# Second norm on ScalarE, and lengths and norms spread by one wide transpose and four shuffles

**Trace summary.** How to read it: one execution, slowest core, us unless ns; L and a number is a source line. 1 busy time by engine, 2 the same in 40 slices (tenths; PEclk the granted TensorE clock), 3 DMA queues, 4 the chain that set the end, 5 groups by cost and what they waited for, 6 DMA issues and landing times.

```text
span 166.8 us, 2884 instructions; the slowest of 8 cores (165.5 to 166.8 us)
## 1 busy us (share of the span) xinstructions
PE 161.2 (97%) x1081; PEld 145.3 (87%) x1081; DVE 142.5 (85%) x371; ACT 85.4 (51%) x149; POOL 22.3 (13%) x40
## 2 busy tenths in 40 slices
PE   6999899999999999999999999999999999999993
PEld 6987688899988988999889889998899899997862
DVE  1869999789999999999999899969999997338983
ACT  4368927896987513362971435455125345441410
POOL 1300627141040013003000040000001300002000
PEclk9999999999999999999999999999999999999999
DMA  5897530540000030000003000000030000000015
GB/s 147 218 310 250 157 118 2 170 144 6 0 0 0 4 126 0 0 4 2 0 0 130 0 0 0 4 0 0 0 126 6 0 0 4 0 0 0 0 63 189
DMA packets 3324, 9.08 MB, mean 54 GB/s; under 512 B 496, under 2 KB 752, under 8 KB 3312
## 3 DMA queue, kind: packets, MB, share of 16 engines
q1 hardware_dynamic: 3168, 8.91, 16.7%
q10 hardware_dynamic: 144, 0.00, 0.0%
HBM read 6.82 MB, written 2.10 MB: 53 GB/s over the span
## 4 chain that ended last, share of the span: by engine, by line
PE 77%; DVE 9%; DMA 8%; ACT 2%; SPq 2%; issue 1%
PE bank L263 14%; PE bank L264 14%; PE bank L265 14%; DMA x<-in_w_fold 8%; PE bank L1119 7%; PE bank L1278 5%; PE bank L1287 4%; PE bank L1279 4%; PE bank L1245 4%; PE bank L1244 4%; PE bank L1146 1%; PE bank L1148 1%; DVE y_gram L845 1%; PE bank L1137 1%; DVE lang_grav L849 1%
## 5 line engine op out<-in xcount | busy, mean ns | idle before, releaser
L263 PE MATMUL bank<-ht_hi,w_lo 128*128 128x256 f32 x120 | 33.9, 283 | 0.0
L264 PE MATMUL bank<-ht_lo,w_hi 128*128 128x256 f32 x120 | 33.3, 277 | 0.0
L265 PE MATMUL bank<-ht_hi,w_hi 128*128 128x256 f32 x120 | 33.3, 277 | 0.0
L263 PEld LDWEIGHTS bank<-ht_hi,w_lo 128*128 128x128 f32 x120 | 22.6, 189 | 0.1
L264 PEld LDWEIGHTS bank<-ht_lo,w_hi 128*128 128x128 f32 x120 | 22.6, 188 | 0.1
L265 PEld LDWEIGHTS bank<-ht_hi,w_hi 128*128 128x128 f32 x120 | 22.5, 188 | 0.0
L545 ACT ACTIVATE z_hi<-bank 128x512 fp32r<-128x512 f32 x16 | 9.4, 587 | 12.1 <-PE bank L265 12.1
L1245 PE MATMUL bank<-z_half,z_hi 128*128 128x256 f32 x64 | 14.7, 276 | 0.0
L1244 PE MATMUL bank<-z_lo,z_hi 128*128 128x256 f32 x64 | 14.7, 276 | 0.0
L405 POOL TENSOR_TENSOR rstd<-var,minus_half 128x2 f32<-128x2 f32 x7 | 5.8, 823 | 62.0 <-DVE var L1052 61.8
L258 DVE TENSOR_TENSOR z_lo<-bank,z_hi 128x512 fp32r<-128x512 f32 x16 | 10.9, 684 | 3.2 <-ACT z_hi L545 3.1
(11 more groups left out here) (201 smaller groups left out, 412.0 us busy)
## 6 DMA issues: line engine op xcount, KB each, us to landing
xs<-in_x SPq DMA_DIRECT2D x3, 512.0 KB, 5.8
y_gram<-in_w_fold SPq DMA_DIRECT2D x2, 512.0 KB, 8.8
y_gram<-in_w_lang_t SPq DMA_DIRECT2D x2, 512.0 KB, 5.7
out_x<-x SPq DMA_DIRECT2D x2, 512.0 KB, 2.6
out_x<-x SPq DMA_DIRECT2D x3, 256.0 KB, 2.1
xs<-in_x SPq DMA_DIRECT2D x2, 256.0 KB, 3.2
lang_grav<-in_w_fold SPq DMA_DIRECT2D x1, 512.0 KB, 10.4
x<-in_w_fold SPq DMA_DIRECT2D x1, 512.0 KB, 12.6
```

Of the source, the lines that this page charges most:

```text
L263: nc.tensor.matmul(dst, lhs_lo, rhs_hi, start=(begins and n == 0), stop=False)
L264: nc.tensor.matmul(dst, lhs_hi, rhs_lo, start=False, stop=False)
L265: last = nc.tensor.matmul(dst, lhs_hi, rhs_hi, start=False, stop=(ends and n == len(pairs) - 1))
```

**Starting point.**

| | before |
|---|---|
| median of 3 runs | 168.68 us |
| profiled execution, its own time | 168.75 us |
| span of its slowest core | 166.8 us (cores 165.5 to 166.8) |
| TensorE busy | 161.2 us (97%) |
| VectorE busy | 142.5 us (85%) |
| ScalarE busy | 85.4 us (51%) |
| GpSimd busy | 22.3 us (13%) |

**Task.**

```python
h = relu(layernorm(x))                       # second norm: (x - mean) * rstd, over 512 nodes
z_l, z_g = h @ W_lang.T, h @ W_grav.T        # (256, 512) each, per batch
zn = z_l / norm(z_l)                         # needs 1 / length of every row
A_l = relu(zn @ zn.T) * not_eye
sq = sum(z_g * z_g)                          # squared norm of every row
A_g = exp(-(sq + sq.T - 2 * z_g @ z_g.T) / (2 * sigma**2)) * not_eye
K = w * row_stochastic(A_l * adj) + (1 - w) * row_stochastic(A_g * adj)
x = x + (K @ v) @ W_O.T
```

**Patch.** In turns 1 to 3 ScalarE makes the second norm as Relu(x * rstd + shift), where VectorE made (x - mean) * rstd; VectorE makes the shift, -mean * rstd. In turn 0 each engine still does one half. In the same turns GpSimd copies `cols` 32 times side by side into a 128x128 tile, TensorE transposes that tile once, and VectorE makes the four 128-column blocks of rows from the result with four shuffles into SBUF. Turn 4 keeps the four transposes.

```diff
+        wide_len = sb("wide_len", [P, P])
+        len_rows = sb("len_rows", [P, D])
-        shift2 = sb("shift2", [P, 1])
+        shift2 = sb("shift2", [P, CT])
@@ gpsimd
                                             ALU.pow).then_inc(cols_made, 1)
+                    if t != LAST_B:
+                        pool.wait_ge(cols_made, b_count)
+                        pool.wait_ge(sq_made[1], b_count)
+                        nc.gpsimd.tensor_copy(wide_len[:, :].rearrange("p (g n) -> p g n", n=DT),
+                                              cols[:].unsqueeze(1).to_broadcast([P, P // DT, DT])).then_inc(
+                            wide_len_made, 1)
@@ scalar
+                def second_norm(row_tiles):
+
+                    act.wait_ge(shift2_made, a_count)
+                    for ct in row_tiles:
+                        last = nc.scalar.activation(normed2[:, ct, :], x2[:, a % 2, ct, :], ACT.Relu,
+                                                    scale=rstd2[:, ct:ct + 1], bias=shift2[:, ct:ct + 1])
+                    last.then_inc(normed_made, 1)
...
+                if t == LAST_A:
+                    second_norm(range(CT))
                 if has_b and t != LAST_B:
                     for ct in range(CT):
                         if ct not in mixed_late(b):
                             mixed_copy(b, ct)
+                        if t < LAST_A and ct == 0:
+                            second_norm(range(CT))
@@ vector
                     dve.wait_ge(rstd2_made, a_count)
+                    nc.vector.scalar_tensor_tensor(out=shift2[:], in0=mv2[:, :, 0], scalar=-1.0, in1=rstd2[:],
+                                                   op0=ALU.mult, op1=ALU.mult).then_inc(shift2_made, 1)
                     if t == 0:
-                        nc.vector.scalar_tensor_tensor(out=shift2[:], in0=mv2[:, 1, 0:1], scalar=-1.0, in1=rstd2[:, 1:2],
-                                                       op0=ALU.mult, op1=ALU.mult).then_inc(shift2_made, 1)
-                    for ct in range(1 if t == 0 else CT):
-                        last = nc.vector.tensor_scalar(normed2[:, ct, :], x2[:, a % 2, ct, :], mv2[:, ct, 0:1],
-                                                       rstd2[:, ct:ct + 1], ALU.subtract, ALU.mult)
-                    last.then_inc(normed_made, 1)
-                    if t == 0:
+                        nc.vector.tensor_scalar(normed2[:, 0, :], x2[:, 0, 0, :], mv2[:, 0, 0:1], rstd2[:, 0:1],
+                                                ALU.subtract, ALU.mult).then_inc(normed_made, 1)
@@ vector, ahead of the distances
                     dve.wait_ge(rows_ready, b_count)
-                    rows = bank[:, rows_bank(b), :].rearrange("p (k c) -> p k c", k=2)
+                    if t == LAST_B:
+                        rows = bank[:, rows_bank(b), :].rearrange("p (k c) -> p k c", k=2)
+                    else:
+                        shuffle_rows(len_rows, bank[:, rows_bank(b), 0:P], len_rows_made)
+                        dve.wait_ge(len_rows_made, b_count)
+                        rows = len_rows[:, :].rearrange("p (k c) -> p k c", k=2)
@@ tensor
-                    pe.wait_ge(cols_made, b_count)
-                    pe.wait_ge(sq_made[1], b_count)
-                    spread(bank[:, rows_bank(b), :], cols, rows_ready)
+                    if t == LAST_B:
+                        pe.wait_ge(cols_made, b_count)
+                        pe.wait_ge(sq_made[1], b_count)
+                        spread(bank[:, rows_bank(b), :], cols, rows_ready)
+                    else:
+                        pe.wait_ge(wide_len_made, b_count)
+                        turned_rows(bank[:, rows_bank(b), 0:P], wide_len, rows_ready)
```

More of the change, by code:

```diff
@@ L235, in program @@
         cols_made = sem("cols_made")
+        wide_len_made = sem("wide_len_made")
         rows_ready = sem("rows_ready")
+        len_rows_made = sem("len_rows_made")
         relu_made = sem("relu_made")
@@ L684, in _ @@
                     fold_move((1,))
-                    act.wait_ge(shift2_made, 1)
-                    nc.scalar.activation(normed2[:, 1, :], x2[:, 0, 1, :], ACT.Relu, scale=rstd2[:, 1:2],
-                                         bias=shift2[:, 0:1]).then_inc(normed_made, 1)
+                    second_norm((1,))
                 if t >= LAST_A and has_b:
```

**Outcome.**

| | before | after |
|---|---|---|
| median | 168.78 us (7 runs) | 170.44 us (7 runs, 170.02 to 170.79) |
| profiled execution, its own time | 168.75 us | 170.02 us |
| span of its slowest core | 166.8 us | 168.3 us (cores 167.3 to 168.3) |
| TensorE busy | 161.2 us (97%) | 161.1 us (96%) |
| VectorE busy | 142.5 us (85%) | 142.3 us (85%) |

What follows compares the result with a forecast made beforehand. TensorE, 97% busy, was taken to set the pace. Stalls of 1.1 us plus 0.2 us for ScalarE's norm, against 1.0 us saved, gave 0.3 to 0.8 us, taken as 0.5: 169.2 us, within 167.7 to 170.2 us 8 times in 10.

Steps and rivals of the forecast that it cites:

- what leaves TensorE: TensorE's queue, turns 1 to 3: four transposes of lengths and norms become one, about 0.33 us a turn, 1.0 us in all.
- how late q_part would be: End of VectorE's turn: shuffles push q_part's operation, roughly 0.4 us later in turn 2 and about 1.0 us in turn 3.
- the stalls for q_part: TensorE at q_part's transpose: stalls of 0.4 us in turn 2 and 0.7 us in turn 3, 1.1 us together.
- one wait of 0.2 us for q_part: Kernel before, turn 2: TensorE already waited 0.2 us for q_part, so its lateness there would stall TensorE.
- the wait of 0.21 us for u_lo: TensorE's wait for VectorE's u_lo, 0.21 us, counted on the saving side but swallowed by the later stall.
- ScalarE's norm in turn 3: TensorE in turn 3: ScalarE's second norm ends just when TensorE wants it, about 0.2 us lost.
- The strongest way to the other side: q_part's lateness absorbed, nine transposes saved in full, the wait for u_lo gone: 167.5 us; no chance of its own given.

**Why the prediction was wrong.**

The prediction said 169.2 us with an upper bound of 170.2; measured were 170.44. The direction was right, and so was the place where most of the stalls stand; the sum was not: +0.5 us was forecast, +1.6 us came. In what follows q_part is the small maximum at the end of VectorE's turn that TensorE transposes in the next turn, and u_lo and z_lo are low parts that VectorE makes for TensorE's products.

**Main cause.** The four shuffles stand on VectorE in the stretch behind which TensorE waits for q_part, and that stretch had next to no slack. Without them the changed kernel took 167.94 us, 0.9954 of the time before; with them 170.44 us, 1.0093. The spread of lengths and norms alone, with the norm left on VectorE, took 170.86 us (1.0112); the norm's move alone 168.72 us (0.9994).

**Right: what leaves TensorE.** Four transposes took 0.60 us and the single one 0.27 us, 0.33 us less in each turn, as forecast.

**Right in turn 3, less so in turn 2: how late q_part would be.** The forecast was that VectorE regains some of the shuffles' time after turn 1 and hardly any after turn 2, so that q_part comes 0.4 us late in turn 2 and 1.0 us late in turn 3. From the start of the turned norm to the start of q_part's operation, the trace of after has 7.29 us where before had 7.01 us in turn 2, and 7.39 us where before had 6.40 us in turn 3: 0.99 us late. In turn 2 the turned norm is late itself, by 0.33 us, so that q_part is 0.61 us late there, more than forecast.

**Wrong, and the step that failed: the stalls for q_part, summed as 1.1 us against 1.0 us saved.** The recorded waits are 0.66 and 0.74 us, 1.4 us, and nothing of the saving was left beside them. Three things explain it.
- The slack was misread. The kernel before had one wait of 0.2 us for q_part on its slowest core, and the prediction placed it in turn 2. It belongs to turn 0, at 12.96 us of the span; the total of the waits has no times in it. Turn 2 had about 0.2 us of slack instead, between the end of q_part at 71.05 us and its transpose. That q_part's lateness of 0.61 us, less this slack, gives the stall of 0.4 us that was forecast for turn 2 is luck: two errors cancel. From the timelines of before:

```profile
12.96 0.32 PE L1119 MATMUL bank<-ident,q_part 128*128 128x128 f32 x1 [0.18 <-DVE q_part L876]
...
70.89 0.16 DVE L876 TENSOR_REDUCE q_part<-qk 128x1 f32<-128x4 f32 x1
71.27 0.27 PE L1119 MATMUL bank<-ident,q_part 128*128 128x128 f32 x1
```

- The saving was subtracted where it could not count. TensorE comes to q_part earlier by what it saved on the transposes, 0.33 us in each turn, and in turn 1 by the wait of 0.21 us for u_lo that it no longer has. Where it then waits for VectorE, the wait grows by just that amount. The stalls had been taken from VectorE's lateness alone, and the saved 1.0 us was then subtracted as well. Of the three savings two lie ahead of a wait for q_part and the third ahead of the wait that opens turn 4: none was kept. With the 1.0 us not subtracted, the forecast's own terms, 1.1 us and 0.2 us for the norm, come to 1.3 us, near the 1.6 us measured.
- A recorded wait is less than what it costs. In the timeline of TensorE after, turn 3, the matmul ahead of the transpose and the transpose are these:

```profile
105.06 0.28 PE L268 MATMUL bank<-ht_lo,w_hi 128*128 128x256 f32 x1
105.18 0.28 PE L269 MATMUL bank<-ht_hi,w_hi 128*128 128x256 f32 x1
106.19 0.32 PE L1141 MATMUL bank<-ident,q_part 128*128 128x128 f32 x1 [0.74 <-DVE q_part L896]
```

The matmuls start 0.12 us apart while each lasts 0.28 us, so they overlap. The transpose starts 1.01 us after the matmul ahead of it and not 0.12 us: 0.89 us are lost for 0.74 us of idle time.

**Wrong in size: ScalarE's norm in turn 3, forecast at 0.2 us and nothing in turn 1.** The waits were 0.48 and 0.19 us. One norm of 128x512 takes ScalarE 0.80 us from SBUF, and the pair 1.52 us, where VectorE had 1.00 us. But this is not what made the kernel slower: with the norm's move alone TensorE lost 0.3 us in turn 3 and gained in turn 1 what it lost there. From q_part's transpose to the turned norm of turn 3 TensorE takes 25.10 us in the kernel before, 25.39 us with the norm's move alone and 25.66 us in the changed kernel, so about half of this loss comes with the shuffles. VectorE's timeline of after has an idle time there that before has not, ahead of the residual (the sum of the batch and its messages, x<-xs,msg):

```profile
124.75 0.69 DVE L262 TENSOR_TENSOR z_lo<-bank,z_hi 128x512 fp32r<-128x512 f32 x1
125.80 0.69 DVE L1060 TENSOR_TENSOR x<-xs,msg 128x512 f32<-128x512 f32 x1 [0.36 <-issue]
```

All four kernels that were run with the shuffles in them have it on every core (0.34 to 0.89 us), and none of the four without. With the spread alone the residual begins as the store of an earlier output from the same buffer lands. In the changed kernel that store was issued at 122.50 us and took 2.7 us, so it had landed at 125.2 us, before z_lo was done; what the 0.36 us are there stays open. The Trainium skill, page "Perfetto Trace Analysis", section "Optimizing Scalar/DVE Operations", says that offloading some work to ScalarE may make sense where VectorE is saturated. Here it gained nothing by itself (168.72 us against 168.51 us of before in the same runs, ratio 0.9994): VectorE is 85% busy, but the time it is spared at that place runs into its wait for the second mixed copy, which ScalarE makes as soon as TensorE's product is there. In turn 2 that wait is 0.23 us in before and 1.07 us with the norm's move alone.

**Missed: the opening of turn 4.** The forecast had no term for it, and no reason why VectorE's lateness should cost nothing there. TensorE's turned kernels wait for the low part of z, 0.33 us, and the first product of the turn, behind the low parts of the nodes, starts 0.18 us later besides. From the rows of turn 3 to the turned kernels TensorE takes 8.32 us where before took 7.96 us, although 0.33 us of transposes are gone from it.

**The strongest way to the other side,** that q_part's lateness is absorbed and 167.5 us come out, is close to what the kernel takes without the shuffles, 167.94 us. With them the lateness was not absorbed.

**What to carry to other kernels.**

When two engines both have no slack, a saving on the one that sets the end counts only up to its next wait for the other: sum each stretch between two meetings by the later of the two engines, and never subtract the saving once more at the end. Work that is moved should land ahead of a wait of the engine that takes it; moving a consumer later in its queue needs the whole chain behind it to have room, not only that one result. And the place of a wait is to be read from a timeline, since a total has no times in it.

**What the runs showed of the hardware that was not expected.**

What ScalarE takes for 128x512 elements depends on its scale and bias operands. In the kernel after (busy us, mean ns | idle before) a Relu from PSUM without operands, a copy from SBUF without operands, the Relu of the messages with a bias for each partition, and the norm with a scale and a bias for each partition are these:

```profile
L533 ACT ACTIVATE ht_hi<-bank 128x512 fp32r<-128x512 f32 x8 | 4.5, 598 | 1.8 <-PE bank L1141 1.8
L503 ACT ACTIVATE ht_hi<-y_gram 128x512 fp32r<-128x512 f32 x2 | 1.2, 614 | 0.0
L694 ACT ACTIVATE msg<-msg,small 128x512 f32<-128x512 f32 x8 | 5.4, 715 | 1.1 <-DVE msg L937 1.1
L667 ACT ACTIVATE att<-x,shift,rstd 128x512 f32<-128x512 f32 x7 | 5.4, 807 | 2.8 <-DVE shift L1078 2.6
```

So the bias adds 101 ns and the scale another 92 ns, while reading from SBUF and not from PSUM adds 16 ns. The Trainium skill, page "VectorE: DVE Perf Modes", section "The TRN2 errata — SBUF-src ops pay a fixed extra latency per instruction", has for ScalarE 224 cycles plus the elements from SBUF and 172 plus the elements from PSUM at 1.2 GHz, by which an estimate is 613 and 570 ns. The copy from SBUF agrees; the operation from PSUM is 28 ns longer, and there the measurement decides.

GpSimd's two small operations on `cols` became shorter although nothing in them changed. The kernel before, then after (busy us, mean ns | idle before):

```profile
L467 POOL TENSOR_SCALAR cols<-cols 128x2 f32<-128x2 f32 x4 | 1.6, 390 | 21.9 <-DVE lang_grav L849 21.9
L470 POOL TENSOR_TENSOR cols<-cols,minus_half 128x2 f32<-128x2 f32 x4 | 3.3, 813 | 0.3
```

```profile
L471 POOL TENSOR_SCALAR cols<-cols 128x2 f32<-128x2 f32 x4 | 0.9, 221 | 22.8 <-DVE lang_grav L869 22.8
L474 POOL TENSOR_TENSOR cols<-cols,minus_half 128x2 f32<-128x2 f32 x4 | 2.8, 700 | 0.3
```

In before they ran beside VectorE's norm in turns 1 to 3 (0.45 and 0.85 us) and without it in turn 4 (0.22 and 0.70 us); in after they have turn 4's durations everywhere. With the norm of turn 3 alone put back on VectorE, they took 0.45 and 0.85 us in turn 3 and 0.22 and 0.70 us in the other turns. The Trainium skill, page "SBUF — State Buffer", section "SBUF: two separate sides", says that VectorE in a two-port mode and GpSimd take one pair of ports by an exclusive lock, so that one blocks until the other has finished. The trace agrees so far as the lengthening goes with VectorE's norm and ends with it; which of the two operations held what, no run here shows.
